# Moving the weighing of attention's values to VectorE and loading its segment mask from HBM

**Profile.** One profiled execution on the slowest core, in us unless ns is written; L12 is line 12 of the kernel. 1 busy time (PEld: TensorE's weight loads), 2 busy tenths in 40 slices (PEclk: granted clock), 3 DMA queues, 4 the chain that ended last, 5 costly groups with the idle time before them and its releaser, 6 DMA issues. The chain is left out here.

```text
span 5792.9 us, 91299 instructions
## 1 busy us (share of the span) xinstructions
PE 4614.5 (80%) x21470; PEld 3161.7 (55%) x21470; DVE 4426.1 (76%) x9250; ACT 2203.1 (38%) x4712; POOL 2983.6 (52%) x3064
## 2 busy tenths in 40 slices
PE   2878767699999999999999999999985555555556
PEld 1323243466666666666666666666664555555555
DVE  6999843399999999999999999999964444444443
ACT  1777700155555555555555555555531000000000
POOL 1000000166666666666666666666643555556553
PEclk9999968699999999999999999999985555555555
DMA  1121235366666666666666666666622333333332
GB/s 55 78 89 67 89 132 198 73 148 142 142 145 144 141 146 143 140 143 147 140 142 145 143 141 146 144 140 143 144 57 57 80 79 80 80 79 80 79 80 57
DMA packets 530895, 665.66 MB, mean 115 GB/s; under 512 B 197864, under 2 KB 306216, under 8 KB 526888
## 3 DMA queue, kind: packets, MB, share of 16 engines
q1 hardware_dynamic: 475512, 581.31, 41.1%
q0 software_dynamic: 52288, 81.11, 6.3%
q10 hardware_dynamic: 2992, 2.09, 0.1%
HBM read 610.28 MB, written 53.94 MB: 115 GB/s over the span
## 5 line engine op out<-in xcount | busy, mean ns | idle before, releaser
L1653 POOL DMA_INDIRECT msg_rows<-a_rows,msg_idx x808 | 795.2, 984 | 644.9 <-ACT msg_idx L1625 415.3
L1505 DVE TENSOR_TENSOR attn_z<-attn_xt,attn_sh 128x512 f32<-128x512 f32 x1010 | 970.0, 976 | 27.6 <-ACT attn_xt L1226 7.2
L1285 POOL DMA_INDIRECT attn_rows<-x_twice,attn_idx x808 | 874.5, 1082 | 223.1 <-issue 203.5
L1239 ACT CAST attn_z_hi<-attn_z 128x512 fp32r<-128x512 f32 x1010 | 623.1, 620 | 616.4 <-DVE attn_z L1505 490.6
L1691 PE MATMUL msg_at_dst<-msg_bwin,msg_pick 128*128 128x64 f32 x1616 | 397.6, 428 | 569.5 <-DVE msg_pick L1717 519.3
L1303 POOL TENSOR_TENSOR acc_den<-acc_den,attn_sums 128x256 f32 x808 | 628.8, 778 | 189.3 <-POOL acc_den L1303 151.5
L1691 PEld LDWEIGHTS msg_at_dst<-msg_bwin,msg_pick 128*128 128x128 f32 x1616 | 360.0, 328 | 643.3 <-DVE msg_pick L1717 554.8
L1319 POOL TENSOR_TENSOR attn_vx<-attn_ex,attn_vw 128x512 f32<-128x512 f32 x202 | 330.9, 1638 | 588.1 <-ACT attn_ex L1264 588.1
L1511 DVE TENSOR_TENSOR attn_z_lo<-attn_z,attn_z_hi 128x512 fp32r<-128x512 f32 x808 | 553.7, 685 | 16.8
L1631 ACT ACTIVATE msg_msg<-msg_pre 128x256 f32<-128x256 f32 x202 | 84.2, 417 | 1232.7 <-DVE msg_pre L1732 971.7
L1732 DVE TENSOR_TENSOR msg_pre<-msg_rows,msg_at_dst 128x256 f32<-128x256 f32 x202 | 85.0, 421 | 610.1 <-remote 568.0
(11 more groups left out here) (285 smaller groups left out, 11034.2 us busy)
## 6 DMA issues: line engine op xcount, KB each, us to landing
attn_sh<-in_edge_sh SPq DMA_DIRECT2D x404, 640.0 KB
attn_dst<-dst_scaled SPq DMA_DIRECT2D x202, 256.5 KB
attn_qwin<-q_rows SPq DMA_DIRECT2D x808, 64.0 KB
msg_dst<-dst_scaled SPq DMA_DIRECT2D x202, 256.0 KB
counts<-chunk SPq DMA_DIRECT2D x15, 3100.0 KB, 9.4
chunk_late<-counts SPq DMA_DIRECT2D x15, 3100.0 KB, 10.5
attn_feat<-in_edge_feat SPq DMA_DIRECT2D x202, 128.0 KB
msg_bwin<-b_rows SPq DMA_DIRECT2D x808, 32.0 KB
```

The lines of the kernel that those rows point to most:

```text
L1239: nc.scalar.copy(z_hi[p][:, c, :], z[:, c % 2, :]).then_inc(high_sb, 1)
L1285: pool.indirect_dma_start(rows[p][:, t, :], None, dram["x_twice"], bass.IndirectOffsetOnAxis(ap=idx[p][:, t:t + 1], axis=0)).then_inc(rows ...
L1505: dve.tensor_tensor(z[:, c % 2, :], xt[p][:], sh[p][:, c, :], ALU.mult).then_inc(z_ready, 1)
L1653: pool.indirect_dma_start(rows[p][:, t, :], None, dram["a_rows"], bass.IndirectOffsetOnAxis(ap=idx[p][:, t:t + 1], axis=0)).then_inc(rows_ ...
```

**Old kernel.**

- time, median of 3 runs: 5794.6 us (5793.73 to 5796.54)
- profiled execution: its own time, its span: 5794.94 us, 5792.9 us
- busy, share of the span: PE 4614.5 us (80%), DVE 4426.1 us (76%), ACT 2203.1 us (38%), POOL 2983.6 us (52%)
- DMA: 665.66 MB, mean 115 GB/s

**Computes.**

```python
def tensor_product(x_e, sh, w, C):          # x_e [E,64], sh [E,9], w [E,128]
    acc = sh[:, 0:1] * (x_e @ C[:, 0, :])
    for s in range(1, S):
        acc = acc + sh[:, s:s + 1] * (x_e @ C[:, s, :])
    return acc * w
...
k = tensor_product(x_dst, edge_sh, wk, Cqk).reshape(-1, H, DQK)
v = tensor_product(x_dst, edge_sh, wv, Cv).reshape(-1, H, DV)
attn = jnp.einsum('ehd,ehd->eh', q[edge_src], k)
amax = jax.ops.segment_max(attn, edge_src, num_segments=n)
ex = jnp.exp(attn - amax[edge_src])
denom = jax.ops.segment_sum(ex, edge_src, num_segments=n)
alpha = ex / (denom[edge_src] + 1e-16)
upd = jax.ops.segment_sum(v * alpha[..., None], edge_src, num_segments=n)
```

**Modification.** The weighing moves from GpSimd to VectorE, between its one-hot matrix and the next group's products z. The mask is no longer computed in the loop: setup takes the difference of each edge's node number and the one before it, scales it and stores it in HBM (`dst_step`), and SyncE loads 512 of these values per group, broadcast to all partitions, after it has waited for the backward scan that last read the buffer. `dst_scaled` loses its extra first element, so a group's load is 512 elements and starts at a multiple of 512. GpSimd is left with gathers and additions.

```diff
@@ -110,7 +110,8 @@
         split = ph.sem("split")
         line_cur = ph.sb("line_cur", [P, T], I32)
         line_scaled = ph.sb("line_scaled", [P, T])
-        before = ph.sb("before", [1, 1])
+        line_prev = ph.sb("line_prev", [P, T], I32)
+        line_step = ph.sb("line_step", [P, T])
         dst_f = ph.sb("dst_f", [P, T])
         first_row = ph.sb("first_row", [P, P])
         base_ps = ph.ps("base_ps", [P, 2, 512])
@@ -120,6 +121,7 @@
         loads = [
             (sb["src_i"][:, 0:T], dram["src_tab"]), (sb["dst_i"][:], dram["dst_tab"]),
             (line_cur[:], dram["dst_line"].rearrange("(p t) -> p t", p=P)),
+            (line_prev[:], dram["dst_line_before"].rearrange("(p t) -> p t", p=P)),
             (sb["x_t"][:], dram["x_t"]),
             (sb["x_rows"][:], dram["x"][0:HB * P, :].rearrange("(h l) d -> l h d", l=P)),
             (sb["L0_W_l"][0:D, :], dram["L0_W_l"]), (sb["L0_W_l"][D:P, :], dram["L0_W_l"]),
@@ -152,9 +154,10 @@
         def _(sp):
             for to, frm in loads[0::2]:
                 sp.dma_start(to, frm).then_inc(loaded, 16)
-            sp.wait_ge(scaled_done, 2)
-            sp.dma_start(dram["dst_scaled"][1:1 + EP].rearrange("(p t) -> p t", p=P), line_scaled[:]).then_inc(scaled_out, 16)
-            sp.dma_start(dram["dst_scaled"][0:1].rearrange("(p t) -> p t", p=1), before[:]).then_inc(scaled_out, 16)
+            sp.wait_ge(scaled_done, 1)
+            sp.dma_start(dram["dst_scaled"].rearrange("(p t) -> p t", p=P), line_scaled[:]).then_inc(scaled_out, 16)
+            sp.wait_ge(scaled_done, 3)
+            sp.dma_start(dram["dst_step"].rearrange("(p t) -> p t", p=P), line_step[:]).then_inc(scaled_out, 16)
             sp.wait_ge(scaled_out, 32)
 
         @block.scalar
@@ -209,7 +212,9 @@
                 dve.tensor_tensor(sb[name + "_lo"][:], paths[name][:], sb[name + "_hi"][:].bitcast(F32), ALU.subtract)
 
             dve.tensor_scalar(line_scaled[:], line_cur[:], DST_SCALE, None, ALU.mult).then_inc(scaled_done, 1)
-            dve.memset(before[:], -DST_SCALE).then_inc(scaled_done, 1)
+            dve.tensor_tensor(line_step[:], line_prev[:], line_cur[:], ALU.subtract).then_inc(scaled_done, 1)
+            dve.wait_ge(scaled_done, 2)
+            dve.tensor_scalar(line_step[:], line_step[:], DST_SCALE, None, ALU.mult).then_inc(scaled_done, 1)
             dve.wait_ge(base_bcast, 1)
             dve.wait_ge(dst_float, 1)
             dve.wait_ge(iota_done, 2)
@@ -1133,6 +1138,7 @@
         feat_in = [ph.sem(f"feat_in{p}") for p in two]
         sh_in = [ph.sem(f"sh_in{p}") for p in two]
         dst_in = [ph.sem(f"dst_in{p}") for p in two]
+        mask_in = [ph.sem(f"mask_in{p}") for p in two]
         qwin_in = [ph.sem(f"qwin_in{p}") for p in two]
 
         xt_ps, hid_ps, q_ps, w_ps, k_ps, v_ps, vt_ps, attn_ps, sum_ps = (
@@ -1146,7 +1152,7 @@
         xt_sb, hid_sb, w_sb, ex_sb, vt_sb, sum_sb, high_sb = (
             ph.sem(n) for n in ("xt_sb", "hid_sb", "w_sb", "ex_sb", "vt_sb", "sum_sb", "high_sb"))
 
-        masked, vx_ready = ph.sem("masked"), ph.sem("vx_ready")
+        vx_ready = ph.sem("vx_ready")
         added, acc_clear = ph.sem("added"), ph.sem("acc_clear")
         STEPS = 1 + TG
@@ -1156,7 +1162,7 @@
         rows = [ph.sb(f"rows{p}", [P, TG, 2 * D]) for p in two]
         feat = [ph.sb(f"feat{p}", [D, GE]) for p in two]
         sh = [ph.sb(f"sh{p}", [P, KC, GE]) for p in two]
-        dst = [ph.sb(f"dst{p}", [P, GE + 1]) for p in two]
+        dst = [ph.sb(f"dst{p}", [P, GE]) for p in two]
         qwin = [ph.sb(f"qwin{p}", [P, TG, HD]) for p in two]
         xt = [ph.sb(f"xt{p}", [P, GE]) for p in two]
         z = ph.sb("z", [P, 2, GE])
@@ -1304,52 +1310,22 @@
 
             pool.memset(sb["acc_den"][:], 0.0).then_inc(acc_clear, 1)
 
-            def make_mask(g, n, p, first):
-                pool.wait_ge(dst_in[p], 16 * (n + 1))
-                if not first:
-                    pool.wait_ge(topped, g - 1)
-                pool.tensor_tensor(mask[p][:, 0:GE], dst[p][:, 0:GE], dst[p][:, 1:GE + 1], ALU.subtract).then_inc(masked, 1)
-
-            def weigh(g, p):
-
-                pool.wait_ge(ex_sb, g + 1)
-                pool.wait_ge(vw_ready, g + 1)
-                if not is_first(g, 0):
-                    pool.wait_ge(vt_ps, g)
-                pool.tensor_tensor(vx[:], ex[p][:, 0:GE], vw[p][:], ALU.mult).then_inc(vx_ready, 1)
-
             for p in two:
                 gather(p, 0, p, True)
-            make_mask(0, 0, 0, True)
             pool.wait_ge(acc_clear, 1)
             gather(2, 1, 0, False)
-            make_mask(1, 0, 1, True)
-            weigh(0, 0)
             gather(3, 1, 1, False)
-            make_mask(2, 1, 0, False)
-            weigh(1, 1)
             gather(4, 2, 0, False)
-            make_mask(3, 1, 1, False)
             add(0, 0)
             with pool.Fori(1, G // 2 - 2) as n:
-                weigh(2 * n, 0)
                 gather(2 * n + 3, n + 1, 1, False)
-                make_mask(2 * n + 2, n + 1, 0, False)
                 add(2 * n - 1, 1)
-                weigh(2 * n + 1, 1)
                 gather(2 * n + 4, n + 2, 0, False)
-                make_mask(2 * n + 3, n + 1, 1, False)
                 add(2 * n, 0)
-            weigh(G - 4, 0)
             gather(G - 1, G // 2 - 1, 1, False)
-            make_mask(G - 2, G // 2 - 1, 0, False)
             add(G - 5, 1)
-            weigh(G - 3, 1)
-            make_mask(G - 1, G // 2 - 1, 1, False)
             add(G - 4, 0)
-            weigh(G - 2, 0)
             add(G - 3, 1)
-            weigh(G - 1, 1)
             add(G - 2, 0)
             add(G - 1, 1)
@@ -1367,10 +1343,13 @@
                     sp.dma_start(sh[p][k * D:(k + 1) * D, :, :], dram["edge_sh"][k::2, edges].partition_broadcast(D)
                                  ).then_inc(sh_in[p], 16)
                 if not first:
-                    sp.wait_ge(masked, g - 1)
                     sp.wait_ge(pick_ready, g - 1)
-                sp.dma_start(dst[p][:], dram["dst_scaled"][bass.ds(g * GE, GE + 1)].partition_broadcast(P)
+                sp.dma_start(dst[p][:], dram["dst_scaled"][bass.ds(g * GE, GE)].partition_broadcast(P)
                              ).then_inc(dst_in[p], 16)
+                if not first:
+                    sp.wait_ge(topped, g - 1)
+                sp.dma_start(mask[p][:, 0:GE], dram["dst_step"][bass.ds(g * GE, GE)].partition_broadcast(P)
+                             ).then_inc(mask_in[p], 16)
                 if not first:
                     sp.wait_ge(q_ps, g - 1)
                 for t in range(TG):
@@ -1489,7 +1468,7 @@
                 dve.wait_ge(dst_in[p], 16 * (n + 1))
                 if not is_first(g, 0):
                     dve.wait_ge(q_ps, g)
-                dve.tensor_tensor(pick[:], dst[p][:, 1:GE + 1].rearrange("p (t e) -> p t e", t=TG),
+                dve.tensor_tensor(pick[:], dst[p][:].rearrange("p (t e) -> p t e", t=TG),
                                   sb["node_of_part"][:, bass.ds(TG * g, TG)].unsqueeze(2).to_broadcast([P, TG, P]),
                                   ALU.is_equal).then_inc(pick_ready, 1)
@@ -1528,11 +1507,19 @@
                 low(*group, 3)
                 low(*group, 4)
 
+            def weigh(g, p):
+
+                dve.wait_ge(ex_sb, g + 1)
+                dve.wait_ge(vw_ready, g + 1)
+                if not is_first(g, 0):
+                    dve.wait_ge(vt_ps, g)
+                dve.tensor_tensor(vx[:], ex[p][:, 0:GE], vw[p][:], ALU.mult).then_inc(vx_ready, 1)
+
             def maxima(g, n, p):
 
                 q = 1 - p
                 dve.wait_ge(attn_ps, g + 1)
-                dve.wait_ge(masked, g + 1)
+                dve.wait_ge(mask_in[p], 16 * (n + 1))
                 dve.tensor_tensor_scan(run[p][:], mask[p][:, 0:GE], b_attn[:], run[q][:, GE - 1:GE],
                                        ALU.add, ALU.max).then_inc(ran, 1)
                 dve.wait_ge(ran, g + 1)
@@ -1555,6 +1542,7 @@
                     dve.tensor_tensor(onehot[:], sb["iota_row"][:].unsqueeze(1).to_broadcast([P, TG, P]),
                                       sb["dst_local"][:, bass.ds(TG * g - TG, TG)].unsqueeze(2).to_broadcast([P, TG, P]),
                                       ALU.is_equal).then_inc(onehot_ready, 1)
+                    weigh(g - 1, 1 - p)
                 if next:
                     split_begin(*after(g, n, p))
                 if front:
@@ -1666,7 +1654,7 @@
                 if not first:
                     sp.wait_ge(pick_ready, g - 1)
                 sp.dma_start(dst[p][:].rearrange("p t e -> p (t e)"),
-                             dram["dst_scaled"][bass.ds(g * GE + 1, GE)].partition_broadcast(P)).then_inc(dst_in[p], 16)
+                             dram["dst_scaled"][bass.ds(g * GE, GE)].partition_broadcast(P)).then_inc(dst_in[p], 16)
                 if not first:
                     sp.wait_ge(picked, g - 1)
```

(4 more changed lines are left out.)

**Effect.** New time over old: 1.0029, so close to no change.

The kernel got slightly slower: 5812.78 us (median; 5797.78 to 5819.72) against 5796.04 us (5789.6 to 5802.64). The ratio is 1.0029, with a 95% interval of 1.0022 to 1.0036. The forecast was 5695 us, in a range of 5630 to 5775 us.

A forecast was written before the change was run, and what follows sets the result against it. VectorE bounds the attention loop, TensorE close behind. Per group 0.69 - 1.0 - 0.2 = -0.51 us, about 103 us less over 202 groups, plus about 4 us setup: 5695 us, likely 5630 to 5775 us.

The forecast's parts named there:

- VectorE sets the pace in the loop: Attention loop: VectorE works 15.16 us of each 15.75 us group and bounds it, TensorE follows closely with 14.68 us.
- the new operation costs 0.69 us: Attention loop, VectorE: one more 128x512 operation a group, its exponentials ready in time, adds 0.69 us a group.
- the first two z, made as a pair, give 1.0 us back: Attention loop, VectorE: the pair overlapping the weighing falls from 2.29 to about 1.30 us; all 1.0 us counted.
- move onto the fifth z and its rest: Attention loop: GpSimd's five additions, starting earlier, land there, so only 0.2 of the 0.45 us mask relief is counted.
- 0.51 forecast: Attention loop: net change a group, 0.69 - 1.0 - 0.2 = -0.51 us, about 103 us less over 202 groups.
- TensorE would stop the gain at 15.2 us a group: Attention loop: TensorE's 14.68 us of work plus its 0.53 us wait for ScalarE's copy make 15.2 us, allowing the gain.
- the mask's load costs nothing: Attention loop: 0.26 MB more a group and loads queued behind SyncE's wait still land in time; nothing added.
- Setup: Before the loops: setup's load, two operations and store add about 4 us.
- the message loop: The message loop does not change.
- The way in which it could end slower: Attention loop: moved additions disturb VectorE as weighing and mask did; 0.69 us x 202 = 139 us, 5938 us; slower 0.09.

The follow-up runs named there:

- the mask's half alone: Against the kernel before: the mask is made in setup and loaded in each group, while GpSimd still weighs the values; 5816.55 us, ratio 1.0045.
- the weighing's half alone: The kernel before with the weighing on VectorE; GpSimd still makes the mask in the loop, setup and loads as before; 5843.41 us, ratio 1.0103.
- narrow additions: The changed kernel with GpSimd's four window additions a group cut to one column of 128 each, waits and counts kept; 5500.48 us, ratio 0.9495.

**Why the prediction was wrong.**

**The main cause.** Taking the weighing and the mask off GpSimd let its additions of the node sums start earlier. There they hold VectorE up for 1.72 us a group, where they had cost it 0.65 us; with the 0.60 us of the weighing that VectorE now does, this is more than the 1.43 us a group that it no longer loses to the removed work. VectorE bounds the attention loop: it is busy for 385.07 of 400 us before and 386.11 after. In the timeline before, the weighing and the mask stretched three of its products z (features times harmonics, five a group) by 1.0 + 0.45 us a group. The four additions stretched two later operations, the last rest (z less its rounded high part) and the second scan of the maxima, by 0.36 + 0.45 us in that timeline, and by 0.65 us together in the means of 400 us. After the change the first two are gone, but the four additions fall on the third and fourth products z and their rests, each 1.01 to 1.22 us long instead of 0.69. From start to start that costs 1.54 us in one group and 1.91 us in the next. By the means, all that GpSimd takes from VectorE fell only from 2.08 to 1.72 us a group, 0.36 us, and the added operation costs 0.60 us. The balance of these means is +0.24 us; the loop measured +0.10 us a group, 20.0 us in all, and the span grew by 21.0 us. So the means give the sign, not the size. Part of the difference is a delay that no duration holds: the pair of z started 0.69 and 0.74 us after the operation ahead of it while GpSimd weighed, and 0.60 us after it since.

**Why the additions moved.** GpSimd works in order: before, weighing, gather, mask, additions. The weighing waited for ScalarE's exponential of the next group, so it held everything behind it; the additions began some 8 us after the exponential. Without the weighing the gather runs right behind the previous additions, GpSimd then sits idle for 5.38 us, and the additions begin the moment ScalarE has copied the sums, while VectorE is still at the first pair of z. With nothing changed but a wait of the gather for the exponential, the changed kernel took 5678.38 us (ratio 0.9801 to the kernel before), and with the additions held until the last rest 5633.8 us (0.9726). With the additions cut to one column, so that most of the node sums are left out, it took 5500.48 us (0.9495).

**Point by point.**

- That VectorE sets the pace in the loop: right. In the two kernels and six variants of them the length of a group is what GpSimd stretches on VectorE, plus 0.60 us if VectorE weighs, plus 13.3 to 13.6 us. With the additions cut to one column TensorE shows busy for all of 400 us, so there the two are at least level.
- That the new operation costs 0.69 us: nearly. Its start is 0.60 us before the next one's.
- That the first two z, made as a pair, give 1.0 us back without the weighing beside them: right. They take 1.29 us, 2.29 before.
- That the additions "move onto the fifth z and its rest" and take back all but 0.2 us of the 0.45 us that the fifth z gains when the mask goes: this is the step that failed. The fifth z and the rests behind it are free after the change; the additions jumped past them to the third and fourth z and their rests. What they cost grew from 0.65 to 1.72 us a group in the means, by 1.07 us, where the forecast had 0.25 us. The forecast had followed the gather to an earlier start, but not asked what would still hold gather and additions behind the next group's exponential. Nothing did: the additions need only the sums of their own group. When a wait put the gather behind that exponential again, the additions came where the forecast had them, behind the gather and on the fifth z or the rests behind it; a group then took 15.01 us, 0.55 us less than before the change (0.51 forecast), and the kernel 5678.38 us (5695 forecast). That the number came so near is in part luck, since VectorE waited some 0.2 us a group for ScalarE in that run.
- That TensorE would stop the gain at 15.2 us a group: wrong, though it did not decide here. With narrow additions a group took 14.13 us. The forecast had added TensorE's busy time, 14.68 us a group, and its wait for ScalarE's copy. The wait, 13.9 us in 400, was no floor of its own: with the additions held back it was gone (0.0 us). Nor was the busy time fixed work: at 14.13 us a group TensorE did the same work.
- That the mask's load costs nothing: it bounds nothing in these runs. VectorE was idle for 0.0 us before the scan that reads the mask, and the two kernels with the same loads and a better place for the additions were 2 to 3% faster than the kernel before. The loaded mask does not show in the length of a group either: with it and without it, and the weighing on the same engine, VectorE's time beyond stretch and weighing differs by 0.04 us at most. No run has the load alone as its one difference.
- Setup: 3.6 us up to the end of the first group, against about 4 us forecast. What follows the attention loop's last group, the message loop for the most part, took 2.6 us less of 1504.5 us, where no change was forecast; no run shows why.
- The way in which it could end slower was named by its mechanism, additions that disturb VectorE in their new place as much as weighing and mask did, but its price was too high: 5938 us against 5812.78 us, because it let none of the relief stand: it had VectorE lose 0.69 us a group, and the loop lost 0.10 us.

**What each half does.** With the mask's half alone the kernel took 5816.55 us (1.0045): the additions slid 1 us forward into the mask's place and cost 0.17 us a group more than mask and additions had together. With the weighing's half alone it took 5843.41 us (1.0103): the additions went to the third and fourth z as in the whole change, and the mask's operation now held up a one-column VectorE operation (0.43 instead of 0.21 us). The two do not add up (together 1.0029), because both act through where GpSimd's remaining work lands. With the additions held to the same late place in both kernels, behind the last rest, the whole change is worth 160 us (5794.08 against 5633.8 us).

**What to carry to other kernels.**

When work leaves an engine that runs in order, look first at which of its waits leaves with it: all that stood behind that wait moves, and where it lands can cost more than the work saved. Before pricing the move, lay the engine's remaining operations on the timeline of the bottleneck engine, from the next thing they wait for, and count which operations they will meet. If they meet the sensitive ones, hold them back with a wait of their own; here one such wait turned +0.3% into -2.0% (on the gather) or -2.7% (on the additions). The kernel before gained nothing from the second of them (5794.08 us), so the place has to be tried.

**What the runs showed of the hardware.**

- Each GpSimd addition of 128x256 elements cost VectorE 0.3 to 0.5 us when it met a product of two SBUF tiles (1.01 to 1.22 us against 0.69), and nothing when VectorE read one operand from PSUM: the value product kept its 0.69 us and the first scan its 1.27 us beside additions. The Trainium skill, in SBUF — State Buffer, section SBUF: two separate sides, has this as an exclusive lock that the first comer holds for a whole instruction; the trace agrees.
- The cost comes by the instruction, not only by the element: an operation of VectorE on one column went from 0.21 to 0.66 us in the mean when an addition ran beside it.
- GpSimd's indirect gathers cost these products nothing: z kept its 0.69 us beside them.
- The second scan, of two SBUF inputs, is stretched too: 1.22 us undisturbed, 1.55 us in the mean before the change and 1.67 us at the worst shown.
